# A graph network: sums at register addresses in PSUM, and a softmax that divides in place

**Profile.** One profiled execution on the slowest core, in us unless ns is written; L12 is line 12 of the kernel. 1 busy time (PEld: TensorE's weight loads), 2 busy tenths in 40 slices (PEclk: granted clock), 3 DMA queues, 4 the chain that ended last, 5 costly groups with the idle time before them and its releaser, 6 DMA issues. The chain is left out here.

```text
span 4094.4 us, 71486 instructions
## 1 busy us (share of the span) xinstructions
PE 2494.7 (61%) x18024; PEld 1959.9 (48%) x18024; DVE 2477.8 (61%) x8545; ACT 1462.6 (36%) x4177; POOL 1920.2 (47%) x2090
## 2 busy tenths in 40 slices
PE   1333332577777457735985666547767756549598
PEld 1333332456556357633445555546666645424345
DVE  8677677566666677754777777755555545540302
ACT  0666663111111169821015656512222239710100
POOL 0777772477776047800017777727777750000000
PEclk9999999788888789957986666665665569869798
DMA  2000000566665023203762211124444435324152
GB/s 98 22 15 14 15 15 20 131 157 154 157 155 137 6 85 101 82 0 150 299 250 53 53 53 52 50 66 137 141 153 136 140 122 145 88 82 191 56 201 97
DMA packets 421245, 417.51 MB, mean 102 GB/s; under 512 B 99568, under 2 KB 387312, under 8 KB 409488
## 3 DMA queue, kind: packets, MB, share of 16 engines
q1 hardware_dynamic: 311072, 267.76, 20.5%
q0 software_dynamic: 53248, 89.99, 8.3%
q10 hardware_dynamic: 56816, 58.40, 4.1%
HBM read 249.99 MB, written 165.97 MB: 102 GB/s over the span
## 5 line engine op out<-in xcount | busy, mean ns | idle before, releaser
L1538 POOL DMA_INDIRECT rel_rows<-relation,rel_idx x416 | 397.0, 954 | 517.5 <-DVE rel_away L1409 391.0
L1968 POOL DMA_INDIRECT messages<-spread_msg,spread_to x416 | 485.1, 1166 | 207.4 <-issue 117.4
L883 POOL DMA_INDIRECT score_rows<-left,score_ends x416 | 413.6, 994 | 257.0 <-issue 118.3
L592 POOL DMA_INDIRECT records<-sort_rec,sort_place x416 | 406.7, 978 | 244.6 <-issue 130.5
L1160 PE MATMUL conv_acc<-conv_dense,kept_cuts 128*128 128x512 bf16 (+1 forms) x1500 | 315.9, 373 | 39.8 <-DMA conv_dense<-dense 39.8
L1115 ACT CAST spread_stage<-spread_counts 128x800 bf16<-128x800 f32 x152 | 125.4, 825 | 484.4 <-PE spread_counts L1104 484.4
L1576 PE MATMUL rel_acc<-rel_hot,rel_rows 128*128 128x128 f32 x832 | 178.6, 382 | 193.1 <-issue 117.5
L1938 PE MATMUL spread_z<-spread_win,spread_hot 128*128 128x128 f32 x832 | 194.6, 408 | 156.3 <-DVE spread_hot L1897 154.6
L470 PE MATMUL sort_got<-sort_base_hi,sort_oht 128*128 128x25 bf16 x416 | 35.8, 182 | 361.2 <-ACT sort_oht L496 361.2
L1938 PEld LDWEIGHTS spread_z<-spread_win,spread_hot 128*128 128x128 f32 x832 | 170.5, 303 | 168.4 <-DVE spread_hot L1897 168.0
L1576 PEld LDWEIGHTS rel_acc<-rel_hot,rel_rows 128*128 128x128 f32 x832 | 154.0, 277 | 201.0 <-issue 140.0
(11 more groups left out here) (410 smaller groups left out, 7290.4 us busy)
## 6 DMA issues: line engine op xcount, KB each, us to landing
relation<-relation_out SPq DMA_DIRECT2D x50, 1280.0 KB
conv_dense<-dense SPq DMA_DIRECT2D x18, 3200.0 KB
dense<-spread_stage ACTq DMA_DIRECT2D x19, 1600.0 KB, 5.8
avg_rows<-messages SPq DMA_DIRECT2D x52, 516.0 KB
score_win<-right SPq DMA_DIRECT2D x416, 64.0 KB
leftsrc<-score_rows ACTq DMA_DIRECT2D x52, 512.0 KB, 3.3
gat_rows<-leftsrc SPq DMA_DIRECT2D x52, 512.0 KB
spread_win<-table SPq DMA_DIRECT2D x416, 64.0 KB
```

Of the source, the lines that this page charges most:

```text
L592: pool.indirect_dma_start(out=d["records"][:, :], out_offset=bass.IndirectOffsetOnAxis(ap=place[:, p, u:u + 1], axis=0), in_=rec[:, p, u, ...
L883: pool.indirect_dma_start(out=rows[:, h, u, :], out_offset=None, in_=d["left"][:, :], in_offset=bass.IndirectOffsetOnAxis(ap=ends[:, h, u: ...
L1538: pool.indirect_dma_start(out=rows[:, h, u, :], out_offset=None, in_=d[table][:, :], in_offset=bass.IndirectOffsetOnAxis(ap=idx[:, h, u:u ...
L1968: pool.indirect_dma_start(out=d["messages"][:, :], out_offset=bass.IndirectOffsetOnAxis(ap=to[:, h, u:u + 1], axis=0), in_=msg[:, h, u, :] ...
```

**Starting point.**

| what | value |
|---|---|
| time, median of 3 | 4104.82 us |
| the profiled execution's own time, and its span | 4096.31 us, 4094.4 us |
| busy: TensorE, VectorE, ScalarE, GpSimd | 61%, 61%, 36%, 47% of the span |
| gat: the loop / avg: the loop | 1469 to 1735 us / 3359 to 3556 us |
| gat: multiplication of a group's rows on VectorE (L1422) | 104 times, 767 ns each |
| gat: one mask's distance (L1501), the four masks' relu (L1505) on ScalarE | 388 ns, 630 ns |
| gat: clearing one table on VectorE (L1466) | 2.83 us, four times |
| merging two tables on VectorE (L1488) | 3.67 us in gat, 3.62 us in avg |
| node phase 0: denominators, reciprocal, division on VectorE (L1698, L1700, L1702) | 0.20, 0.40, 0.82 us, five times |

**Reference program.**

```python
# layer 0 (gat), H = 8 heads of C = 16 features
alpha = jnp.einsum('ehc,hc->eh', m, att)
amax  = segment_max(alpha, dst)
expa  = jnp.exp(alpha - amax[dst])
denom = segment_sum(expa, dst)
a     = expa / (denom[dst] + 1e-16)
out   = segment_sum(x_l[src] * a[:, :, None], dst)
# layer 2 (avg)
m     = segment_sum(vals[:, None] * x[cols], rows)
```

**Change tried.** Gat and avg get phases of their own. All eight PSUM banks together hold the targets: bank b takes the windows that start at nodes 384 b to 384 b + 383, 512 columns wide, and TensorE accumulates each tile's product straight into the window's register address. At the end ScalarE copies the banks out and VectorE adds the 128 shared columns between neighbours. In gat, every second group's masks come from VectorE by one comparison; in avg all do. The softmax phase sums the exponentials of each target by two further scans of the same kind, takes the reciprocal and multiplies, so that gat's rows are scaled by finished weights; the denominators' tables, their products and the node phase's division go. The window starts are clipped to NP - P (NP is 3,200, P is 128).

```diff
+def place_bins(v, bins, starts, made, count):
+    v.tensor_scalar(bins, starts, float(BW), None, ALU.is_ge).then_inc(made, 1)
+    for b in range(2, BANKS):
+        v.wait_ge(made, count + b - 1)
+        v.scalar_tensor_tensor(bins, starts, float(b * BW), bins, ALU.is_ge, ALU.add).then_inc(made, 1)
+    v.wait_ge(made, count + BANKS - 1)
+    v.scalar_tensor_tensor(bins, bins, float(512 - BW), starts, ALU.mult, ALU.add).then_inc(made, 1)
+class Bins:
+    def zero(self, pe):
+        for b in range(BANKS):
+            pe.matmul(self.acc[:, b * 512:(b + 1) * 512].rearrange("p (q l) -> p q l", l=P), self.k["zerob"][:, :],
+                      bc(self.k["zerob"][:, :], [P, 4, P], 1), start=True, stop=False)
+    def add(self, pe, bins, rows, hots):
+        for u, at in enumerate(bins):
+            m = pe.matmul(self.acc[:, bass.ds(at, P)], rows[u], hots[u], start=False, stop=False, skip_group_check=True)
+        return m
...
+    def own(self, act):
+        act.wait_ge(self.total, 1)
+        for b in range(BANKS):
+            act.copy(self.k["agg"][:, b * BW + P:b * BW + 512], self.acc[:, b * 512 + P:(b + 1) * 512]).then_inc(self.moved, 1)
+    def shared(self, v):
+        v.wait_ge(self.moved, 1)
+        v.tensor_copy(self.k["agg"][:, 0:P], self.acc[:, 0:P])
+        for b in range(1, BANKS):
+            to = self.k["agg"][:, b * BW:b * BW + P]
+            v.wait_ge(self.moved, b + 1)
+            v.tensor_tensor(to, to, self.acc[:, b * 512:b * 512 + P], ALU.add)
 def softmax_phase(nc, d, k):
...
+            v.tensor_scalar(kept[:, 0:CL], shut[:, 0:CL], 0.0, None, ALU.is_equal)
...
+            v.wait_ge(expd, n4)
+            v.tensor_tensor_scan(rf[:, :], kept[:, 0:CL], vf[:, :], 0.0, ALU.mult, ALU.add).then_inc(total, 1)
+            v.wait_ge(total, 3)
+            v.scalar_tensor_tensor(bf[:, :], kept[:, 1:CL + 1], 0.0, rf[:, :], ALU.is_equal, ALU.mult).then_inc(total, 1)
+            v.wait_ge(total, 4)
+            v.tensor_tensor_scan(rf[:, ::-1], kept[:, 1:CL + 1][:, ::-1], bf[:, ::-1], 0.0, ALU.mult, ALU.add).then_inc(total, 1)
...
+            for e in range(2):
+                v.wait_ge(total, 12 + e)
+                v.scalar_tensor_tensor(rf[:, :], away[e], full[:, e:e + 1], rf[:, :], ALU.add, ALU.max).then_inc(total, 1)
+            v.wait_ge(total, 14)
+            v.tensor_scalar(rf[:, :], rf[:, :], 1e-16, None, ALU.add).then_inc(total, 1)
+            v.wait_ge(total, 15)
+            v.reciprocal(rf[:, :], rf[:, :]).then_inc(total, 1)
+            v.wait_ge(total, 16)
+            for q in range(n4):
+                at = slice(4 * q * P, min(CT, 4 * q + 4) * P)
+                v.tensor_tensor(vf[:, at], vf[:, at], rf[:, at], ALU.mult).then_inc(divided, 1)
+def gat_phase(nc, d, k):
...
+        M = 4
...
+        @block.vector
+        def _(v):
+            def step(i):
+                for h in range(SLOTS):
+                    for b in range(2):
+                        g, m = number(i, h, b), (2 * h + b) % M
+                        at = bass.ds(g * G, G)
+                        if b == 0:
+                            v.wait_ge(loaded[h], (i + 1) * 16)
+                        past(v, summed, g - M + 1)
+                        v.tensor_tensor(msg[:, m].rearrange("p g (h c) -> p g h c", h=H),
+                                        rows[:, h, b * G:b * G + G, :].rearrange("p g (h c) -> p g h c", h=H),
+                                        k["alpha"][:, at, :].unsqueeze(3).to_broadcast([P, G, H, C]), ALU.mult
+                                        ).then_inc(scaled, 1)
+                        if b == 1:
+                            v.tensor_tensor(hot[:, m], bc(k["loc"][:, at], [P, G, P], 2), bc(k["iota"][:, :], [P, G, P], 1),
+                                            ALU.is_equal).then_inc(marks, 1)
...
+        @block.scalar
+                    for u in range(G):
+                        w = act.activation(far[:, u, :], k["iota"][:, :], ACT.Abs, bias=k["loc"][:, bass.ds(g * G + u, 1)], scale=-1.0)
+                    w.then_inc(fars, 1)
...
+                    act.activation(hot[:, m], far[:, :, :], ACT.Relu, scale=-1.0, bias=1.0).then_inc(masks, 1)
...
+        @block.tensor
+        def _(pe):
+            def step(i):
+                for h in range(SLOTS):
+                    for b in range(2):
+                        g, m = number(i, h, b), (2 * h + b) % M
+                        at = bin_registers(nc, mybir.EngineType.PE, k["bin_i"][0:1, bass.ds(g * G, G)])
+                        pe.wait_ge(marks if b else masks, i * SLOTS + h + 1)
+                        pe.wait_ge(scaled, g + 1)
+                        bins.add(pe, at, [msg[:, m, u, :] for u in range(G)], [hot[:, m, u, :] for u in range(G)]
+                                 ).then_inc(summed, 1)
+def mean_phase(nc, d, k):
...
+        @block.vector
...
+                    at = bass.ds((i * SLOTS + h) * U, U)
+                    v.wait_ge(loaded[h], (i + 1) * 16)
+                    v.tensor_tensor(loc[:, h, :], rows[:, h, :, D], start[:, at], ALU.subtract).then_inc(locs, 1)
+                    v.wait_ge(locs, i * SLOTS + h + 1)
+                    for b in range(2):
+                        g, m = number(i, h, b), (2 * h + b) % M
+                        past(v, summed, g - M + 1)
+                        v.tensor_tensor(hot[:, m], bc(loc[:, h, b * G:b * G + G], [P, G, P], 2), bc(k["iota"][:, :], [P, G, P], 1),
+                                        ALU.is_equal).then_inc(masks, 1)
...
+        @block.tensor
...
+                        at = bin_registers(nc, mybir.EngineType.PE, bin_i[0:1, bass.ds(g * G, G)])
+                        pe.wait_ge(loaded[h], (i + 1) * 16)
+                        pe.wait_ge(masks, g + 1)
+                        bins.add(pe, at, [rows[:, h, b * G + u, 0:D] for u in range(G)], [hot[:, m, u, :] for u in range(G)]
+                                 ).then_inc(summed, 1)
 def node_phase(nc, d, k, layer, table=None, cuts=False):
...
-                    v.tensor_scalar(nrm[:, :, :], dp[:, 0:NB, :], 1e-16, None, ALU.add).then_inc(e["den"], 1)
-                    v.wait_ge(e["den"], i + 1)
-                    v.reciprocal(nrm[:, :, :], nrm[:, :, :]).then_inc(e["inv"], 1)
-                    v.wait_ge(e["inv"], i + 1)
-                    v.tensor_tensor(a[:, :, :].rearrange("p a (h c) -> p a h c", h=H),
...
-                    v.tensor_tensor(hs[:, :, :], hs[:, :, :], a[:, :, :], ALU.add).then_inc(e["fresh"], 1)
+                    v.tensor_tensor(hs[:, :, :], hs[:, :, :], tp[:, 0:NB, :], ALU.add).then_inc(e["fresh"], 1)
```

More of the change, by code:

```diff
@@ L61 @@
 STRIPES = [(p, min(PL, PR - p)) for p in range(0, PR, PL)]
+BW = 384
+BANKS = (NP - P) // BW
+assert (NP - P) % BW == 0 and BANKS == 8
 assert PR % PB == 0 and PB * Q == P and PB % PG == 0 and TC <= P and PS % PB == 0 and PR % PS == 0 and QC <= 512
@@ L133, in node_registers, with bin_registers @@
         skip_runtime_bounds_check_because="a run's node is an edge's end or a self-loop's: below NP")[1]
+def bin_registers(nc, engine, bins):
+    return nc.values_load_multi_w_load_instructions(
+        bins, engines=[engine], min_val=0, max_val=BANKS * 512 - P,
+        skip_runtime_bounds_check_because="a window's place among the banks is made from a node that is at most NP - P")[1]
 def number(i, h, b=0):
@@ L1266, in _ @@
             m.then_inc(fulled, 1)
+            pe.wait_ge(total, 6)
+            for c in range(2):
+                m = pe.transpose(line[:, c, :], ends[:, c:c + 1], k["ident"][:, :])
+            m.then_inc(lined, 1)
+            pe.wait_ge(total, 11)
+            for c in range(2):
+                m = pe.transpose(fullp[:, c:c + 1], lf[:, c * P:(c + 1) * P], one[:, :])
+            m.then_inc(fulled, 1)
             for q in range(n4):
-                pe.wait_ge(expd, q + 1)
+                pe.wait_ge(divided, q + 1)
                 if q >= 4:
@@ new lines, in _ @@
+            v.tensor_copy(ends[:, 0:1], rf[:, 0:1])
+            v.tensor_tensor(ends[:, 1:2], rf[:, CL - 1:CL], alike[:, :], ALU.mult).then_inc(total, 1)
+            v.wait_ge(lined, 2)
+            for e in range(2):
+                w = v.tensor_copy(lv[:, e:2 * P:2].rearrange("o (h c) -> o h c", h=H),
+                                  line[:, e, :].rearrange("o (c h) -> o h c", h=H))
+            w.then_inc(total, 1)
+            v.wait_ge(total, 7)
+            v.tensor_tensor_scan(lf[:, 0:2 * P], stay[:, 0:2 * P], lv[:, 0:2 * P], 0.0, ALU.mult, ALU.add).then_inc(total, 1)
@@ new lines, in _ @@
+            v.wait_ge(total, 8)
+            v.scalar_tensor_tensor(lv[:, 0:2 * P], stay[:, 1:2 * P + 1], 0.0, lf[:, 0:2 * P], ALU.is_equal, ALU.mult
+                                   ).then_inc(total, 1)
+            v.wait_ge(total, 9)
+            v.tensor_tensor_scan(lb[:, 0:2 * P][:, ::-1], stay[:, 1:2 * P + 1][:, ::-1], lv[:, 0:2 * P][:, ::-1], 0.0,
+                                 ALU.mult, ALU.add).then_inc(total, 1)
```

(252 more changed lines are left out.)

73 lines of the change are left out of this document (37 added, 36 removed).

**Predicted.** The prediction took TensorE to bound both loops. Gains of 136 (gat), 62 (avg), 13, 12 and 2 us, less 59 (softmax) and 5 (place chains), made 161 us: about 3945 us, predicted as 3950 us, range 3900 to 4020.

**Outcome.** Change in run time: -4.3%.

The changed kernel takes 3929.43 us (median of 4 runs, 3910.96 to 3934.31) against 4104.65 us before: a ratio of 0.9566, 95% interval 0.9533 to 0.9599, so 175 us less. The forecast was 3950 us with a range of 3900 to 4020. The profiled execution took 3930.56 us, its span is 3928.4 us.

The account below looks back on a forecast made before the run.

Parts of the forecast that it names:

- In gat four engines hand one accumulator pair round: Gat loop before: TensorE, ScalarE, VectorE and GpSimd each busy for most of 266 us, 2.56 us a group.
- in avg ScalarE sets the pace: Avg loop before: ScalarE makes every mask and is busy for 187 of 197 us.
- TensorE bounds both loops afterwards, at 1.25 us a group: Both loops after: TensorE is the limit; gat falls from 266 to 130 us, avg from 197 to about 135.
- the four register loads: TensorE's queue in both loops: loads cost 0.3 to 0.4 us a group, beside 0.97 us for eight weight loads.
- VectorE and ScalarE come to about 1.0 us a group: Loops after the change: both engines need about 1.0 us a group, under the 1.25 us taken for the group.
- Avg's transfers still fit: Avg loop: transfers busied the DMA engines for 0.52 of the stage, about 102 us, and still fit.
- The softmax grows by 59 us: Softmax phase: added scans, passes, row between, multiplications and reciprocal cost 59 us, with part hidden under the exponentials.
- The reciprocal: Softmax phase: one reciprocal of 3,328 columns at 6.4 ns a column, about 21 us.
- The small terms: Gains: clearing four tables before gat 13 us, node phase division 12, end merges 2; loss: place chains about 5.
- the places: The place chains were to add about 5 us.
- The way to a slower kernel: Both loops at 2.1 us a group: gat gains only 48 us, avg loses 21, time near 4115 us; slower 0.04.

**Why the prediction was right.**

The main cause, stated outright: before the change ScalarE set the pace of both loops, and afterwards TensorE does. ScalarE made four masks a group (1.90 us) and in gat copied the denominators out as well (0.57 us), 2.47 us together, while gat's group took 2.56 us; of gat's 266 us it waited 33.5 us, 16.0 of them once, ahead of its first copy. In avg it was busy for 187 of 197 us. Three steps unload it, and the last two work only together. Leaving the denominators to the softmax, with masks on ScalarE and sums in SBUF as before, took gat's loop from 266 to 194 us and the kernel to 4066.27 us. ScalarE's copies were 59 us of work, against these 72 us; TensorE's second products and GpSimd's adds left with them, and no run separates the three. From there, sums in PSUM alone gave 4060.66 us and masks on VectorE alone 4077.15 us (one run of each of the three): the two loops together took 392 us with neither, 392 us with the first and 399 us with the second, so neither gains alone. Both together gave 3929.43 us, 137 us less, and 239 us for the loops. Sums in PSUM alone leave ScalarE at 94% busy; masks alone put VectorE, which still adds, at 89%.

Point by point:

- *In gat four engines hand one accumulator pair round, each busy for most of it; in avg ScalarE sets the pace.* Right for avg. For gat the forecast left open which engine held the loop, and the traces name ScalarE there too.
- *TensorE bounds both loops afterwards, at 1.25 us a group.* Right in kind: with the register loads taken out of TensorE's queue the loops fell from 122.2 and 117.2 us to 110.2 and 104.7. The size was off: groups took 1.18 and 1.13 us. The term that was mis-sized is the four register loads. The prediction took 0.3 to 0.4 us from a gap on VectorE; in TensorE's queue they took 0.20 us (two groups' weight loads and the gap behind them: 2.26 us with the register loads, 1.86 us without). Taking them out gave back only 0.12 us a group of the loops, because VectorE in gat and the transfers in avg are close behind. Eight weight loads at 0.93 us and 0.20 us of register loads make the 1.13 us of avg's groups; gat's took 0.05 us more. That is why gat gained 144 us and not 136, and in part why avg gained 77 and not 62: the forecast put avg's loop at 135 us, above its own 104 groups of 1.25 us.
- *VectorE and ScalarE come to about 1.0 us a group in gat and don't hold it.* Held, barely: VectorE is busy for 98.5 us of the loop, 0.95 us a group, and TensorE waits for it, 12.6 us in all, once the register loads are gone.
- *Avg's transfers still fit.* Held: the DMA engines were 0.84 busy, and TensorE hardly waited; at 105 us a loop they are 0.93 busy.
- *The softmax grows by 59 us, because nothing else runs there.* Measured 58.1 us. The reciprocal was put at 21 us from the growth between two narrow ones, 6.4 ns a column, and took 20.95 us for 3,328 columns, 6.3 ns each. A pass that multiplies costs 3.63 us, 5.8 times less. The Trainium skill (VectorE: DVE Perf Modes, First, the fixed hardware budget) says that the reciprocal divides in iterations with a repeat count of 8; the trace shows the price, 5.8 passes, and can't show the iterations.
- *The small terms: 13 us before gat, 12 us in the node phase, 2 us at the ends, 5 us lost on the places.* Measured 11.2, 8.6, 1.3 (3.1 gained in gat, 1.8 lost in avg), and 4.5 us lost at avg's start. With the tables' clearing gone, VectorE waits 4.96 us for the first rows ahead of gat's loop. The node phase is uncertain by some 5 us: four other kernels with the same new node phase took 145.8 to 146.9 us for it, where this profile has 151.2.
- *The way to a slower kernel, register loads and addresses that stall TensorE by 1.1 us a group*, did not come about: 0.20 us of loads, and products to register addresses that follow one another at about the pitch before (sixteen weight loads in 2.04 us with registers reloaded, in 1.86 us without, where eight took 0.97 us before).

The forecast's sum, 161 us, is 18 us less than the 179 us that the changed stages gave. That the two profiled spans differ by 166 us, so close to that sum, is chance: the unchanged stretch between gat and avg took 12.5 us longer in the profile after.

What stays open: how gat's 72 us from the denominators divide among the three engines they left, and why stretches whose code is the same differ by up to 12 us between profiles.

**What to carry to other kernels.**

Where engines hand work round, add up each engine's time for one round before judging a change: two changes that each only move the limit to the next engine can be worth nothing alone (here 4061 and 4077 us against 4066) and 137 us together. A sum that needs a read, an add and a write on VectorE can run on TensorE, if all its targets fit the banks and the products' engine has room, and its price there is the address loads. A serial tail that one engine must do alone, such as a reciprocal of 3,328 columns, can be read off beforehand from narrow instances of the same instruction, and it is paid in full.

**What the runs showed of the hardware.**

Four register loads in TensorE's queue cost 0.20 us a group of eight product instructions (sixteen weight loads with the gap behind them took 2.26 us with two such sets of loads, 1.86 us without), about half of the 0.42 us gap that VectorE showed ahead of a group before.

VectorE's multiplication of a group's rows took 767 ns on average before, with GpSimd adding beside it, and 689 ns after, with GpSimd idle. The Trainium skill (GPSIMD Engine Reference, Specifications) says that GpSimd shares its SBUF interfaces with VectorE and that instructions with two SBUF inputs contend; the multiplication has two, and the trace agrees: before, 37 of the 104 multiplications took 0.85 to 0.97 us, each with a GpSimd addition beside it, and the others 0.68 or 0.69 us; after, none took more than 0.69 us. Most of the others had an addition beside them too, so that alone doesn't decide it, and no run here changes GpSimd's work alone.

With sums back in SBUF and masks split, gat's loop ran at a granted clock of 0.84 on average, where all other versions of the loop had 0.98 or more. TensorE waited there up to 2.3 us at a time for VectorE, but in the version with all masks on ScalarE it idled as much of the loop (121 of 195 us busy) and kept 0.98; why the clock fell in the one and not in the other, no run here shows. In a stretch granted 0.50, the lower of the two levels, 1.2 GHz, sixteen weight loads spanned 3.49 us, against 1.86 us at 1.00, 2.4 GHz, in the kernel whose registers are loaded once; TensorE's queue holds no register loads in either:

```profile
1600.37 3.49 PEld L1570 LDWEIGHTS gat_acc<-gat_hot,gat_msg 128*128 128x128 f32 x16 [0.81 <-DVE gat_msg L1517]
```
